# Attention scores from two scaled fp16 parts, two heads side by side in the array's rows

## What was changed

q and k are scaled by powers of two and split in two fp16 parts. Three products of parts remain, so a head has 48 rows, and the maximum takes two rows more. Heads 0 and 1 of a group lie in rows 0 to 49, heads 2 and 3 in rows 64 to 113. In q's tile the rows of the other half are zero. In the attention stage a score matmul uses 50 rows of one half and all 128 columns, issued as pairs of the two halves; a maxima matmul uses 48 rows of one half there, and all 112 rows in the MLP stage. The value matmuls keep their 32-column tiles, but are no longer split in pieces of 256 columns. The scales come from a bound on |q| and |k|, found per sequence from the largest |x| and once from the weights' column sums. The load of the stacks of group 3 is issued ahead of the load of the next x, not behind it.

```diff
-Q_RUNS = ((0, 3, 0), (3, 2, 0), (5, 1, 0))
-K_RUNS = ((0, 3, 0), (3, 2, 1), (5, 1, 2))
-KR = HD * 6
+Q_RUNS = ((0, 2, 0), (2, 1, 1))
+K_RUNS = ((0, 2, 0), (2, 1, 0))
+KR = HD * 3
-KM = KR + 3
+KM = KR + 2
+HALF = P // 2
+KALL = HALF + KR
...
-        q_st = sb("q_st", [P, 3, HG, S], BF16)
-        k_st = sb("k_st", [P, 3, HG, S], BF16)
+        q_st = sb("q_st", [P, 3, HG, S], F16)
+        k_st = sb("k_st", [P, 3, HG // 2, S], F16)
...
-                if not last:
-                    load_xt(b + 1, f)
-                stack(b, 3)
+                stack(b, 3)
+                if not last:
+                    load_xt(b + 1, f)
...
+            def find_top(b):
+                pe.wait_ge(x_diag_done, b + 1)
...
+                pe.matmul(psum[:, 5, 0:P], ones[:, :], x_diag[:, :], start=True, stop=True, skip_group_check=True)\
+                    .then_inc(x_max_mm, 1)
...
-            def across(bank, col, weights, at, moving, n, start, stop):
-
-                for i in range(0, P, columns[0]):
-                    mm = pe.matmul(psum[i:i + columns[0], bank, col:col + n], weights[..., at + i:at + i + columns[0]],
-                                   moving, start=start, stop=stop, skip_group_check=True)
-                return mm
...
-                        mm = across(mx_bank(b, e), col, q_st[0:KR, buf, j, :], t * P, k_st[0:KR, buf, j, a:end], end - a,
-                                    start=True, stop=not masked)
+                        rows = slice(HALF * (j // 2), HALF * (j // 2) + KR) if paired[0] else slice(0, KALL)
+                        mm = pe.matmul(psum[:, mx_bank(b, e), col:col + end - a],
+                                       q_st[rows, buf, j, t * P:(t + 1) * P], k_st[rows, buf, j % 2, a:end],
+                                       start=True, stop=not masked, skip_group_check=True)
...
-                for i in range(2):
-                    for t, a, e, col in ST_UNITS[u]:
-                        mm = across(2 * h + i, col, k_st[0:KM, STACK_OF[g], 2 * h + i, :], t * P,
-                                    q_st[0:KM, STACK_OF[g], 2 * h + i, a:e], e - a, start=True, stop=True)
+                for t, a, e, col in ST_UNITS[u]:
+                    for i in range(2):
+                        rows = slice(HALF * i, HALF * i + KM)
+                        mm = pe.matmul(psum[:, 2 * h + i, col:col + e - a],
+                                       k_st[rows, STACK_OF[g], h, t * P:(t + 1) * P],
+                                       q_st[rows, STACK_OF[g], 2 * i + h, a:e],
+                                       start=True, stop=True, skip_group_check=True)
...
-                if len(pieces) == 1 and t > 0:
-                    pieces = ((t, a, a + BANK // 2, col), (t, a + BANK // 2, e, col + BANK // 2))
...
-                        take(steps, share[2])
-                        take(product, 1)
-                        take(steps, share[3])
+                        take(steps, share[2] + share[3])
...
+            def top_of_x(b):
...
+                dve.tensor_reduce(x_top[:, :], x_t.rearrange("p c n -> p (c n)"), AX.X, ALU.max,
+                                  apply_absolute_value=True).then_inc(x_top_done, 1)
+                dve.wait_ge(x_top_done, b + 1)
+                dve.tensor_scalar(x_diag[:, :], id_sb[:, :], x_top[:, 0:1], None, ALU.mult).then_inc(x_diag_done, 1)
...
-                dve.tensor_copy(m_parts[:, 1, :], m_rest[:, :]).then_inc(m_mid, 1)
-                dve.wait_ge(m_mid, b * 4 + g + 1)
-                dve.tensor_tensor(m_parts[:, 2, :], m_rest[:, :], m_parts[:, 1, :], ALU.subtract)\
-                    .then_inc(m_split, 1)
+                dve.sem_inc(m_split, 1)
```

More of the change, by code:

```diff
@@ L40 @@
 SCALE = float(HD) ** -0.5
-Q_RUNS = ((0, 3, 0), (3, 2, 0), (5, 1, 0))
-K_RUNS = ((0, 3, 0), (3, 2, 1), (5, 1, 2))
-KR = HD * 6
+Q_RUNS = ((0, 2, 0), (2, 1, 1))
+K_RUNS = ((0, 2, 0), (2, 1, 0))
+KR = HD * 3
 STORED = 16 * 2 * len(Q_RUNS)
-KM = KR + 3
+KM = KR + 2
+HALF = P // 2
+KALL = HALF + KR
+M_UNIT = 256.0
+TOP = 6
+ROTATED = 1.5
+EXPONENT = 0x7F800000
 W1_SCALE = 1.0 / 16
@@ L210, in build @@
         m_col = sb("m_col", [P, P], F32)
-        m_rest = sb("m_rest", [HG * T, P], F32)
-        m_parts = sb("m_parts", [HG * T, 3, P], BF16)
+        m_parts = sb("m_parts", [HG * T, 2, P], F16)
+        w_abs = sb("w_abs", [P, NC, 2, D], F32)
+        w_sums = sb("w_sums", [P, 2], F32)
+        ones = sb("ones", [P, P], F32)
+        x_top = sb("x_top", [P, 1], F32)
+        x_diag = sb("x_diag", [P, P], F32)
+        x_max = sb("x_max", [P, 1], F32)
+        bound = sb("bound", [P, 2], F32)
+        power = sb("power", [P, 2], F32)
+        qk_scale = sb("qk_scale", [P, 2], F32)
+        next_scale = sb("next_scale", [P, 1], F32)
+        exp_scale = sb("exp_scale", [P, 1], F32)
         dump = sb("dump", [P, 4, P], BF16)
@@ L241, in build @@
         m_found = sem("m_found")
-        m_hi, m_mid, m_split = sem("m_hi"), sem("m_mid"), sem("m_split")
+        m_hi, m_split = sem("m_hi"), sem("m_split")
+        w_abs_done, w_sums_mm, w_sums_done = sem("w_abs_done"), sem("w_sums_mm"), sem("w_sums_done")
+        x_top_done, x_diag_done, x_max_mm, x_max_done = (
+            sem("x_top_done"), sem("x_diag_done"), sem("x_max_mm"), sem("x_max_done"))
+        bound_done, power_done, qk_scaled, next_scaled, exp_scaled = (
+            sem("bound_done"), sem("power_done"), sem("qk_scaled"), sem("next_scaled"), sem("exp_scaled"))
+        zeros_in = sem("zeros_in")
         m_rows = sem("m_rows")
@@ L308, in store_parts @@
                     for r, m, part in (Q_RUNS, K_RUNS)[n % 2]:
-                        src = rows[:, part:part + m, :] if n % 2 == 0 else \
+                        src = rows[:, part:part + m, :] if n % 2 == 1 else \
                             rows[:, part, :].unsqueeze(1).to_broadcast([HG * HD, m, S])
@@ L323, in stack @@
                     sp.sem_inc(sp_passed, 1)
-                for qk, st in ((0, q_st), (1, k_st)):
+                if first(b) and g == 0:
+                    sp.wait_ge(zeros_in, 16 * 4)
+                    sp.wait_ge(pool_ready, 3)
+                for qk in range(2):
                     if half == 0:
@@ L327, in stack @@
                         sp.sem_inc(sp_passed, 1)
-                    sp.dma_start(st[0:KR, buf, :, :].rearrange("p j n -> p (j n)"),
-                                 scratch[c, qk, half].rearrange("r (d j) n -> (r d) (j n)", j=HG))\
-                        .then_inc(stacked[buf], 16)
+                    rows = scratch[c, qk, half].rearrange("r (d j) n -> (r d) (j n)", j=HG)
+                    for i in range(2):
+                        heads = slice(2 * i * S, (2 * i + 2) * S)
+                        if qk == 0:
+                            dst = q_st[HALF * i:HALF * i + KM, buf, 2 * i:2 * i + 2, :].rearrange("p j n -> p (j n)")
+                            sp.dma_start(dst, rows[0:KM, heads]).then_inc(stacked[buf], 16)
+                        else:
+                            dst = k_st[HALF * i:HALF * i + KR, buf, :, :].rearrange("p j n -> p (j n)")
+                            sp.dma_start(dst, rows[0:KR, heads]).then_inc(stacked[buf], 16)
             def max_rows(b, g):
@@ L334, in max_rows @@
                 sp.sem_inc(sp_passed, 1)
-                for r in range(3):
-                    sp.dma_start(q_st[KR + r:KR + r + 1, STACK_OF[g], :, :].rearrange("p j (t n) -> p (j t) n", n=P),
-                                 m_parts[:, r, :]).then_inc(m_rows, 16)
+                for r in range(2):
+                    for i in range(2):
+                        at = HALF * i + KR + r
+                        row = q_st[at:at + 1, STACK_OF[g], 2 * i:2 * i + 2, :].rearrange("p j (t n) -> p (j t) n", n=P)
+                        sp.dma_start(row, m_parts[2 * T * i:2 * T * (i + 1), r, :]).then_inc(m_rows, 16)
             def load_x(b):
@@ L381, in one @@
                     store_parts(b + 1, 1)
+            sp.wait_ge(pool_ready, 2)
+            for c in range(2):
+                for half in range(2):
+                    sp.dma_start(scratch[c, 0, half, 3], q_st[0:HG * HD, 0, 0, :]).then_inc(zeros_in, 16)
             store_parts(0, 0)
@@ L411, in project_v @@
                 mm.then_inc(v_mm, 1)
+            def find_top(b):
+                pe.wait_ge(x_diag_done, b + 1)
+                if first(b):
+                    pe.wait_ge(ready, 1)
+                else:
+                    pe.wait_ge(mx_read, b * MXB)
+                pe.matmul(psum[:, 5, 0:P], ones[:, :], x_diag[:, :], start=True, stop=True, skip_group_check=True)\
+                    .then_inc(x_max_mm, 1)
             def project_qk(b, n, h):
@@ L572, in times_v @@
                 pieces = ST_UNITS[u]
-                (t, a, e, col) = pieces[0]
-                if len(pieces) == 1 and t > 0:
-                    pieces = ((t, a, a + BANK // 2, col), (t, a + BANK // 2, e, col + BANK // 2))
-                for i, (t, a, e, col) in enumerate(pieces):
```

(74 more changed lines are left out.)

72 lines of the change are left out of this document (33 added, 39 removed).

## What the kernel has to compute

```python
q, k = rope(heads(x @ wq)), rope(heads(x @ wk)); v = heads(x @ wv)
attn = softmax(where(causal, q @ k.T / sqrt(16), -inf))
x = layernorm(x + (attn @ v) @ wo)
h = concatenate([x, -x]); h = relu(s0 * (h @ sign(k0))) * 2     # 1024 wide
h = relu(s1 * (h @ sign(k1))) * 2;  h = s2 * (h @ sign(k2))
out = layernorm(x + h)
```

## Where the time went without the edit

| | |
|---|---|
| median of 3 runs | 1916.28 us (1914.23 to 1919.36) |
| the profiled execution: time, span | 1914.83 us, 1913.0 us |
| PE busy | 1799.3 us (94%) |
| DVE busy | 1402.9 us (73%) |
| ACT busy | 834.0 us (44%) |
| POOL busy | 357.4 us (19%) |
| L507 matmuls for scores, for maxima | 326.6 us, 457.1 us |
| L579 matmuls with v | 320.4 us |
| L756 exponentials | 557.3 us in 576 instructions |
| q_st and k_st stack loads | 768.0 KB each, 32 of each |

### One profiled run, no edit

One profiled execution on the slowest core, in us unless ns is written; L12 is line 12 of the kernel. 1 busy time (PEld: TensorE's weight loads), 2 busy tenths in 40 slices (PEclk: granted clock), 3 DMA queues, 4 the chain that ended last, 5 costly groups with the idle time before them and its releaser, 6 DMA issues.

```text
span 1913.0 us, 45829 instructions
## 1 busy us (share of the span) xinstructions
PE 1799.3 (94%) x19137; PEld 952.0 (50%) x19137; DVE 1402.9 (73%) x4350; ACT 834.0 (44%) x980; POOL 357.4 (19%) x358
## 2 busy tenths in 40 slices
PE   5599999999999999999999999999999999999898
PEld 2244545545554455545455454554555445554454
DVE  4677589765988669874898658977599866988334
ACT  0356431674227632375225643157422773237521
POOL 4211220221202311122211122012120231202100
PEclk9589999999999999999999999999999999999999
DMA  6610622206402144023422052320631214401000
GB/s 193 167 58 4 148 54 64 69 5 153 100 13 69 36 121 100 13 69 84 105 71 71 9 132 58 77 68 4 155 85 28 69 36 121 100 13 47 2 1 23
DMA packets 63327, 133.63 MB, mean 70 GB/s; under 512 B 10897, under 2 KB 30097, under 8 KB 56977
## 3 DMA queue, kind: packets, MB, share of 16 engines
q1 hardware_dynamic: 63120, 130.71, 27.0%
HBM read 71.17 MB, written 58.72 MB: 68 GB/s over the span
## 4 chain that ended last, share of the span: by engine, by line
PE 69%; DVE 11%; issue 6%; ACT 5%; DMA 5%; POOL 3%; SPq 1%; POOLq 0%; DVEq 0%; ACTq 0%
PE psum L507 20%; PE psum L477 18%; PE psum L579 9%; PE psum L466 6%; PE psum L493 5%; ACT region L756 4%; DMA k_st<-scratch 4%; PE psum L431 3%; DVE mx L1007 3%; PE psum L408 3%; PE psum L397 3%; PE psum L676 2%; DVE mx L1003 2%; DVE dump L1011 1%; POOL rstd L841 1%
## 5 line engine op out<-in xcount | busy, mean ns | idle before, releaser
L756 ACT ACTIVATE region<-psum 128x1024 f32<-128x1024 f32 x576 | 557.3, 1026 | 275.9 <-PE psum L507 275.3
L1007 DVE TENSOR_REDUCE mx<-psum 128x1 f32<-128x512 f32 (+2 forms) x1120 | 574.2, 525 | 102.6 <-PE psum L507 95.6
L477 PE MATMUL psum<-region,w 128*128 128x512 f16 x2048 | 519.9, 378 | 0.0
L507 PE MATMUL psum<-k_st,q_st 96*32 96x512 bf16 (+7 forms) x3768 | 457.1, 333 | 48.1 <-DMA k_st<-scratch 24.8
L749 ACT ACTIVATE region<-psum 128x512 f16<-128x512 f32 x256 | 152.8, 597 | 556.9 <-PE psum L477 445.1
L507 PE MATMUL psum<-q_st,k_st 99*32 99x512 bf16 (+4 forms) x5976 | 326.6, 328 | 20.2 <-ACT region L756 11.2
L579 PE MATMUL psum<-region,v_all 128*32 128x256 f32 (+3 forms) x4096 | 320.4, 408 | 4.1 <-POOL region L850 2.1
L850 POOL TENSOR_SCALAR_AFFINE_SELECT region<-region 128x512 f32<-128x512 f32 x256 | 169.4, 680 | 750.4 <-ACT region L756 749.9
L477 PEld LDWEIGHTS psum<-region,w 128*128 128x128 f16 x2048 | 195.1, 97 | 213.3
L507 PEld LDWEIGHTS psum<-k_st,q_st 96*32 96x32 bf16 (+1 forms) x3768 | 151.9, 96 | 282.0 <-DVE mx L1011 56.9
L1011 DVE CUSTOM_DVE_ANT_0 dump<-psum,tri_sb 128x128 bf16<-128x128 f32 x896 | 235.3, 281 | 0.0
(11 more groups left out here) (76 smaller groups left out, 1247.4 us busy)
## 6 DMA issues: line engine op xcount, KB each, us to landing
scratch<-parts SPq DMA_DIRECT2D x64, 384.0 KB, 4.4
q_st<-scratch SPq DMA_DIRECT2D x32, 768.0 KB, 7.6
k_st<-scratch SPq DMA_DIRECT2D x32, 768.0 KB, 8.5
scratch<-parts SPq DMA_DIRECT2D x64, 256.0 KB, 4.5
region<-in_xt SPq DMA_DIRECT2D x8, 1024.0 KB, 6.4
x_res<-in_x SPq DMA_DIRECT2D x8, 1024.0 KB, 9.1
scratch<-parts SPq DMA_DIRECT2D x64, 128.0 KB, 4.3
out<-y SPq DMA_DIRECT2D x16, 512.0 KB, 3.1
```

Source lines behind the costliest of these rows:

```text
L477: mm = pe.matmul(psum[:, q, :], w1[:, c, o * P:(o + 1) * P], a[:, c, :], start=(c == 0 and i == 0), stop=(c == 7 and i == 1), skip_group_c ...
L507: mm = pe.matmul(psum[i:i + columns[0], bank, col:col + n], weights[..., at + i:at + i + columns[0]], moving, start=start, stop=stop, skip ...
L756: act.activation(probs[:, U % RING, 2 * h:2 * h + 2, :], psum[:, 2 * h:2 * h + 2, :], ACT.Exp, scale=SCALE).then_inc(exp_done, 1)
L1007: op = dve.tensor_reduce(mx[:, g % 2, j, t, a // BANK:a // BANK + 1], psum[:, bank, col:col + wide], AX.X, ALU.max)
```

## On the chip

Change in run time: +2.7%.

The kernel takes 1970.28 us (median; 1953.27 to 1973.20) against 1915.26 us before: slower, by a ratio of 1.0272 (95% interval 1.024 to 1.0305). The profiled execution of the changed kernel took 1973.20 us with a span of 1971.4 us.

What follows compares the result with a forecast made beforehand. TensorE, busy in nearly all of the attention stage, was taken as the bound, with ScalarE and VectorE close behind. 17 + 4 - 9 - 1.5 us a batch over eight, less 5 setup, gave 1837 us, taken as 1830 (1780 to 1880).

Steps and rivals of the forecast that it cites:

- the sum: Whole kernel: 17 + 4 - 9 - 1.5, about 10.5 us a batch, 84 over eight, less 5 of setup, giving 1837 us.
- Scores 0.98 us a unit, halved, give 17 us a batch: Attention stage: two heads side by side cut a four-head score unit to about 0.49 us, 36 units a batch.
- switches take back 9: Attention stage: changes between 64-row and 32-column tiles cost 0.12 us each, two a unit, 36 units, 9 us a batch.
- 0.3 us or more as the way to slower: Attention stage: switches drain the array, 72 a batch take 22 us, kernel about 1940 us; chance of slower 0.07.
- The stack load gives 4 us a batch: Attention stage: group 3's load, 11.65 us in the chain, goes first with half the bytes, saving an estimated 4 us.
- The scale's chain 1.5 us a batch: Each batch: a 2048-column maximum, a matmul and five small operations add 1.5 us.
- setup 5 us: Kernel setup: the change adds 5 us, once.

## Afterwards

### Why the prediction was wrong

The forecast was 1830 us (1780 to 1880), faster with a chance of 0.90; the kernel takes 1970.28 us, slower by 2.7%.

**The main cause was in no term of the sum: TensorE's clock in the first sequence.** The sum counted eight equal sequences at one speed. In the first attention stage the changed kernel runs at a granted clock of 0.50 (1.2 GHz) through 100 to 160 us with TensorE busy 59.18 of 60 us; from the first to the last exponential of the stage it takes 172.3 us against 116.6 before. With the old arrangement of scores, maxima and products in the first sequence alone the kernel took 1915.8 us, level with 1916.2 before beside it. With only that sequence's maxima as whole-array matmuls over 112 rows, in place of 48 rows of one half, it took 1922.4 us. So undoing the maxima of one stage of eight gives back 48 of the 55 us. These parts do not add up: with the value products back in halves everywhere, and nothing else, the kernel gave back 32 us, 14.5 of them in the first sequence, where the clock was then high for most of 160 to 200 us. The later stages follow a dense MLP stage at 2.4 GHz and mostly keep it, and have no mask matmuls (over all 128 rows, they add the causal mask) among their maxima; the first follows a start with low stretches (0.62 from 60 to 80 us, 0.55 from 80 to 100 us), and with the new maxima the clock rises only near 160 us and falls back. Whether the fewer rows, the kind of tile or the more frequent switches between kinds (241 against 159 in the recovered stage) keep it low stays open. The sign was there before the change: the kernel before ran at 0.50 from 60 to 100 us and rose to 0.86 and 1.00 in its first attention stage. The forecast never looked at the first sequence's clock.

The Trainium skill, "TensorE: Matmul & The Clock Gate", section "What's actually happening", says that the array's clock is low by default and that activity releases it, by how busy TensorE has been. That the default is low no run here shows. In the changed kernel TensorE was busy 20.00 of 20 us at 0.50 (100 to 120 us), and 18.21 of 20 us at 1.00 in the same stretch with the maxima over 112 rows, so the busy time of a profile, which has the pauses of switches in it, does not tell by itself when the clock is released.

**"Scores 0.98 us a unit, halved, give 17 us a batch; switches take back 9."** The net of 8 us of TensorE work was nearly right in size: its busy time in a middle attention stage fell from 95.76 to 89.82 us, 5.9 us. The score term alone was too large: the busy time of score matmuls fell from 326.6 to 267.1 us over eight sequences, 7.4 us each and not 17, though part of the switches stands in that figure. The step that failed is that this would shorten the stage. It took 101.2 us before and 101.9 us after; TensorE's idle time grew by 6.7 us (5.4 to 12.1). The changed kernel waits 3.6 us for exponentials, 4.2 us for maxima on VectorE and 1.8 us for the new scale there. In the kernel before the first two were 1.5 and 1.2 us. VectorE's 72.3 us of work did not change, and ScalarE and VectorE both wait for scores that TensorE makes between its products: a product of 512 columns a head, no longer divided, keeps it for 1.00 us. With the product alone back in halves the kernel took 1938.1 us, with 12.9 us less in the six middle sequences together and 4.3 us less in the last, and those six were then level (1358.8 us) with the same six when scores, maxima and products all keep the old arrangement (1360.1 us). So the forecast also gave no price to the loss of the halves, and the score pairs, net of their switches, shortened no stage.

**Switches at 0.12 us each, and 0.3 us or more as the way to slower.** The price was about right. Between two matmuls of 128 columns the next start comes 0.06 us later without a change of tiles and 0.15 to 0.16 us later with one, so a switch costs about 0.10 us at the high clock and 0.11 at the low one; a middle stage changes its kind of tile (how many rows and columns a matmul takes, up to 32, 64 or 128) 81 times where it did 17 times, an estimated 6.4 us against the 9 forecast. The Trainium skill, "TensorEngine Tiling (Array Packing)", section "Key Properties", says that a change of tiling mode drains TensorE; the trace agrees, with that 0.10 us. But the price was right by luck: it was read from sixteen score matmuls that took 0.98 us of the chain behind a projection, and the same sixteen take 0.97 us behind a product in their own kind of tiles, where nothing switches:

```profile
1121.94 0.97 PE psum L507 x16
```

The kernel did come out slower, but not by the way of 0.3 us a switch. Not foreseen were the switches of the first sequence, where each mask matmul over 128 rows stands among maxima over 48: 241 in its stage, where it had 18.

**"The stack load gives 4 us a batch."** TensorE's waits for k_st fell from 24.8 us to 3.0 us, 2.7 us a sequence over eight (us in total, times, longest; before and after):

```profile
PE psum L507 <- DMA k_st<-scratch: 24.8, 7, 10.8
```

```profile
PE psum L581 <- DMA k_st<-scratch: 3.0, 1, 3.0
```

This mechanism was right and near its size. It is probably part of why the kernel with the old arrangement of matmuls everywhere and the rest of the change took 1899.7 us, 16 us less than before.

**"The scale's chain 1.5 us a batch, setup 5 us."** TensorE waits 1.8 us for the scale in a middle sequence, behind a maximum over 2048 columns, near the forecast. The setup was mis-signed: the first exponential starts at 87.4 us, not 95.2, 7.8 us earlier.

**A cost that the forecast left out:** the exponential takes its scale from a column, 1116 ns against 1026, 52 us more of ScalarE. With a constant in its place the kernel took 1967.7 us, so it is not on the path while TensorE sets the pace. The Trainium skill, "ScalarE: Activation LUTs", section "What ACT_TABLE_LOAD costs", puts about 93 ns on each such operand; the trace agrees with 90 ns.

### What to carry to other kernels

Look at the granted clock of each stage, and above all of the first, before pricing a change of tiles: new matmuls can leave the clock at 1.2 GHz where the old ones lifted it, and in one stage of eight that cost more here than all that was saved. Count the switches between kinds of tiles from the order of the matmuls, masks and transposes too: about 0.10 us each is little, until small matmuls of two kinds alternate. Busy time taken from TensorE shortens a stage only if no other engine then sets the pace; ask which wait ends last after the change, and whether a longer undivided matmul group starves the engines that it used to feed. Undoing the change in one stage alone is a cheap test when the loss lies in one stage.

### What the runs showed of the hardware

Rows with zeros in q did not keep the clock down: of the 112 rows of the maxima that brought it back only 48 hold a head's q, the others hold zeros there (k's rows are not zero), and the clock rose from 0.50 to 1.00. With maxima over 48 rows alone TensorE was busy 20.00 of 20 us and stayed at 0.50.

A change between kinds of tiles puts off the next matmul by about 0.10 us at either level of the clock (0.16 against 0.06 us from start to start behind 128 columns at the high one, 0.22 against 0.11 at the low one).

Two score matmuls of 512 columns in the two halves of the rows take as long as one. In the changed kernel the next matmul starts 0.22 us after the pair (start us, us)

```profile
425.41 0.39 PE L604 MATMUL psum<-q_st,k_st 50*128 50x512 f16 x2 [0.20 <-ACT region L797]
425.63 0.38 PE L581 MATMUL psum<-k_st,q_st 48*128 48x512 f16 x1
```

and in the kernel before, 0.43 us after the same two heads in 32-column tiles:

```profile
1091.06 0.61 PE L507 MATMUL psum<-q_st,k_st 99*32 99x512 bf16 x8
1091.49 0.39 PE L507 MATMUL psum<-k_st,q_st 96*32 96x512 bf16 x4
```

A pair thus halves the time of its two heads. A maxima matmul over 48 rows shares the array in the same way: one and four score matmuls, all of 512 columns, take three times 0.22 us to the next start:

```profile
405.94 0.39 PE L581 MATMUL psum<-k_st,q_st 48*128 48x512 f16 x1
405.94 0.82 PE L604 MATMUL psum<-q_st,k_st 50*128 50x512 f16 x4
406.60 0.38 PE L581 MATMUL psum<-k_st,q_st 48*128 48x512 f16 x1
```
